# Second group's router work moved behind the bus, one mixer product moved ahead of the router logits, keys copied by ScalarE

## The edit

ScalarE copies the keys of group 0 (VectorE did). On VectorE, `neg_mean(3)` and the scores of group 0 stand ahead of `router_hidden(0)`; the steps of group 1's router and the low parts of the bus weights stand later, and `gated_context` of both groups stands sooner. On TensorE one mixer product of tile 1 stands ahead of `router_logits(0)`, and group 1's router products stand later. On ScalarE the order of `exp_arc(0)` and `take_probs(0)` is exchanged, and group 1's router exponentials stand later. GpSimd begins the low parts of `W_fc` after `probs` and not after the gates.

```diff
@@ gpsimd
-            pool.wait_ge(s["gate_ready"], 1)
+            pool.wait_ge(s["probs_ready"], 1)
             wf_low(0)
@@ scalar
             take_q(0)
+            take_k(0)
...
             exp_router(0)
+            take_probs(0)
             exp_arc(0)
-            take_probs(0)
             wf_high(3)
...
-            router_hidden(1)
             layernorm(0)
...
-            exp_router(1)
             exp_arc(1)
             take_row(0)
             exps(1)
+            router_hidden(1)
             take_v(1)
...
                 hid_high(i)
+                if i == 0:
+                    exp_router(1)
@@ tensor
             values(0)
+            pe.wait_ge(s["h0_ready"], 4)
+            mixer(0, 0, [1])
             router_logits(0)
...
             pe.wait_ge(s["h0_ready"], NT)
+            arc_logits(0)
             mixer(0, 0, [0])
-            arc_logits(0)
-            mixer(0, 0, [1])
+            mixer(0, 1, [1])
             transpose_x(4)
...
             arc_transpose(0)
-            mixer(0, 1, [1])
-            router_up(1)
             mixer(0, 1, [2])
             mixer_end(0)
             queries_keys(1)
-            router_logits(1)
             arc_logits(1)
+            router_up(1)
             mixer(1, 0, [3])
...
                 mlp_up(i)
+                if i == 0:
+                    router_logits(1)
@@ vector
-            def take_k(g):
-                dve.wait_ge(s["qk_ready"], g + 1)
-                v.tensor_copy(ks[:, group_span(g)], ps_qk[g][2 * DH:4 * DH, :]).then_inc(s["k_taken"], 1)
...
             scan(0, 0)
-            take_k(0)
             scan(0, 1)
             h0_add(3)
             h0_stats(3)
             h0_moments(3)
             h0_var(3)
+            neg_mean(3)
+            max_scores(0)
+            shift_scores(0)
             router_hidden(0)
-            max_scores(0)
-            neg_mean(3)
-            shift_scores(0)
             h0_add(4)
...
             dve.wait_ge(s["xt_act"], NT)
-            route_of(1)
             arc_probs(0)
+            gated_context(0)
+            gated_arc(0)
             bus_low(0)
             bus_low(1)
-            gated_context(0)
-            gated_arc(0)
             scan(1, 0)
-            router_hidden(1)
-            scan(1, 1)
+            route_of(1)
             dve.wait_ge(s["b_in"], 16)
             rms_arg(0)
+            scan(1, 1)
             rms_arg(1)
             mixer_out(0)
...
-            router_shift(1)
             arc_shift(1)
             take_mean(0)
...
+            router_hidden(1)
             probs_factors(1)
             make_probs(1)
+            router_shift(1)
+            square_of(0)
+            square_of(1)
             router_sums(1)
             router_gates(1)
-            square_of(0)
+            square_of(2)
+            gated_context(1)
             gated_arc(1)
-            square_of(1)
-            square_of(2)
             hid_low(2)
             square_of(3)
-            gated_context(1)
             square_of(4)
```

## The program it belongs to

```python
route_in = xn.mean(axis=1)                                  # per image
logits = silu(route_in @ router_w1) @ router_w2 + router_b2
probs = softmax(logits)                                     # p_medium, p_full = probs[:, 1], probs[:, 2]
_, ys = scan(ema_step, 0, xh)                               # ssm_out, along the tokens of an image
a1, a2 = softmax(q1 @ k1.T * sc), softmax(q2 @ k2.T * sc)
slr_out = ((a1 - slr_lam * a2) @ v) @ slr_wo
mixed = ssm_out + (p_medium + p_full) * slr_out
mixed[:, -1:] += p_full * arc_ctx                           # attention of the last token to 64 landmarks
out = concat([mixed, xn]) @ mix_w
out = residual + rms(out, w_norm_out)
summary = out.mean(axis=1) @ bus_compress                   # the bus: per image, added to all its tokens
out = out + 0.1 * (softmax(..) @ (summary @ bus_publish)) @ bus_expand
h = h + out
h = h + spikes(square(relu(layernorm(h) @ W_fc.T)) @ W_proj.T)
```

## The kernel as it stood

| | |
|---|---|
| time, median of 3 runs | 85.46 us (85.31 to 85.69) |
| profiled execution: its time, its span | 85.18 us, 83.5 us |
| granted TensorE clock, mean over the span | 0.993 |
| TensorE matmul busy | 75.8 us (91%) |
| VectorE busy | 64.0 us (77%) |
| ScalarE busy | 51.0 us (61%) |
| GpSimd busy | 45.3 us (54%) |
| chain that ended last | PE 49%, DVE 31%, issue 7%, ACT 4%, DMA 4%, POOL 2% |

### One profiled run, no edit

How to read it: one execution, slowest core, us unless ns; L and a number is a source line. 1 busy time by engine, 2 the same in 40 slices (tenths; PEclk the granted TensorE clock), 3 DMA queues, 4 the chain that set the end, 5 groups by cost and what they waited for, 6 DMA issues and landing times.

```text
span 83.5 us, 1920 instructions
## 1 busy us (share of the span) xinstructions
PE 75.8 (91%) x648; PEld 63.4 (76%) x648; DVE 64.0 (77%) x210; ACT 51.0 (61%) x134; POOL 45.3 (54%) x94
## 2 busy tenths in 40 slices
PE   4989999999995999999999999899999999999700
PEld 2269987996674677787678788699989899999600
DVE  0266957956999889968968885649939999999990
ACT  1658753778795488669342989599558519940000
POOL 7569999760002306958999089880985202760000
PEclk9999999999999999999999999999999999999997
DMA  1999993899200000000000000000000020200211
GB/s 12 316 364 399 417 432 137 232 424 377 69 0 0 12 8 0 0 0 0 8 0 0 0 0 0 0 0 8 0 0 4 0 59 0 67 0 0 59 53 53
DMA packets 3126, 7.32 MB, mean 88 GB/s; under 512 B 513, under 2 KB 1581, under 8 KB 2861
## 3 DMA queue, kind: packets, MB, share of 16 engines
q1 hardware_dynamic: 2709, 6.96, 22.7%
q10 hardware_dynamic: 408, 0.24, 1.0%
HBM read 6.43 MB, written 0.59 MB: 84 GB/s over the span
## 4 chain that ended last, share of the span: by engine, by line
PE 49%; DVE 31%; issue 7%; ACT 4%; DMA 4%; POOL 2%; DVEq 1%
PE bank L1021 9%; DVE xhat L1539 7%; PE bank L871 4%; PE bank L877 4%; PE bank L863 4%; DMA patches_and_w<-patches_w_dram 4%; PE bank L896 3%; PE bank L1030 3%; PE bank L1104 3%; PE bank L1110 2%; PE bank L1105 2%; PE bank L902 2%; DVE xhat L1535 2%; DVE ssm L1325 2%; DVE xhat L1570 2%
## 5 line engine op out<-in xcount | busy, mean ns | idle before, releaser
L544 POOL TENSOR_TENSOR pw_lo<-square,pw_hi 128x360 fp32r<-128x360 f32 (+1 forms) x10 | 8.2, 820 | 8.7 <-DVE square L1516 8.6
L842 PE MATMUL bank<-wp_lo,pw_hi 128*120 128x256 f32 (+1 forms) x40 | 11.4, 286 | 0.0
L843 PE MATMUL bank<-wp_hi,pw_lo 128*120 128x256 f32 (+1 forms) x40 | 11.2, 280 | 0.0
L844 PE MATMUL bank<-wp_hi,pw_hi 128*120 128x256 f32 (+1 forms) x40 | 11.2, 279 | 0.0
L1104 PE MATMUL bank<-f_hi,wf_lo 128*128 128x360 f32 (+1 forms) x32 | 9.8, 318 | 0.1
L1105 PE MATMUL bank<-f_hi,wf_hi 128*128 128x360 f32 (+1 forms) x32 | 9.2, 299 | 0.0
L495 POOL TENSOR_TENSOR rs<-ve,minus_half 120x2 f32<-120x2 f32 (+1 forms) x5 | 3.5, 702 | 9.8 <-DVE ve L1278 9.8
L729 ACT ACTIVATE relu<-bank 128x360 f32<-128x360 f32 (+1 forms) x16 | 6.5, 409 | 2.5 <-PE bank L1110 2.5
L734 ACT ACTIVATE pw_hi<-relu 128x360 fp32r<-128x360 f32 (+1 forms) x16 | 7.1, 445 | 0.5
L531 POOL TENSOR_TENSOR wf_lo<-patches_and_w,wf_hi 128x512 fp32r<-128x512 f32 x4 | 5.4, 1371 | 3.3 <-DVE gate L1393 3.3
L843 PEld LDWEIGHTS bank<-wp_hi,pw_lo 128*120 128x120 f32 (+1 forms) x40 | 7.1, 178 | 0.0
(11 more groups left out here) (190 smaller groups left out, 215.1 us busy)
## 6 DMA issues: line engine op xcount, KB each, us to landing
patches_and_w<-patches_w_dram SPq DMA_DIRECT2D x5, 308.0 KB, 4.6
patches_and_w<-w_fc_dram SPq DMA_DIRECT2D x1, 1024.0 KB, 5.0
patches_and_w<-w_proj_dram SPq DMA_DIRECT2D x1, 1024.0 KB, 7.7
pack_c<-pack_c_dram SPq DMA_DIRECT2D x1, 832.0 KB, 8.2
patches_and_w<-patches_dram SPq DMA_DIRECT2D x2, 324.0 KB, 5.9
pack_b<-pack_b_dram SPq DMA_DIRECT2D x1, 513.5 KB, 6.8
pack_a<-pack_a_dram SPq DMA_DIRECT2D x1, 384.0 KB, 6.0
out_dram<-a SPq DMA_DIRECT2D x3, 120.0 KB
```

The costliest lines, as they stand in the source:

```text
L544: g_.tensor_tensor(hid_lo[:, m, group_span(g)], square[:, i % NBUF, 0:G_TOKENS[g]], hid_hi[:, m, group_span(g)].bitcast(F32), ALU.subtract ...
L842: mm(out, left[0], right[1], start=start, stop=False)
L843: mm(out, left[1], right[0], start=False, stop=False)
L844: return mm(out, left[0], right[0], start=False, stop=stop)
```

## Forecast, written ahead of the run

From 20 to 46 us TensorE and VectorE were taken to set the end in turn, each waiting for the other. Bus 0.3 us sooner, early part and MLP about cancelling: 85.46 to 85.15 us, range 84.6 to 85.7.

## On the chip

Faster: a run takes 0.62% less time than it did.

The changed kernel takes 84.86 us (median of 13 runs, 84.41 to 85.25) against 85.46 us before (13 runs). The ratio is 0.9938 with a 95% interval of 0.9918 to 0.9958, which is 0.53 us of 85.46 (0.36 to 0.70); the two medians differ by 0.60 us. The forecast was 85.15 us, 84.6 to 85.7. The profiled execution of the changed kernel took 84.6 us, with a span of 82.9 us and a mean granted TensorE clock of 0.985.

A forecast was written before the change was run, and what follows sets the result against it.

The forecast's parts named there:

- The early part: Ahead of group 0's norm: mixer_end(0) starts about 0.5 us sooner, gain expected lost, mixer_out(0) stays near 37.73.
- the removal of the router's shift: VectorE ahead of group 0's bus mean: the shift begun at 40.31 goes; the mean comes about 0.3 us sooner.
- The bus 0.3 us sooner: Group 0's bus mean, at 41.13 before, comes about 0.3 us sooner, and all up to mlp_up follows it.
- The MLP of group 0 about even: The removed 0.37 us wait ahead of mixer_end(1) and some 0.4 us waiting ahead of context(1) about cancel.
- the counter-term: Ahead of context(1): probabilities are copied later and TensorE waits some 0.4 us for them.
- The relu of the second product: ScalarE holds the relu of 48.62 behind exp_router(1) until about 49.4; its wait growing was the strongest way to slower.
- The order of the scores: neg_mean(3) makes VectorE wait 0.69 us for GpSimd; router hidden step follows scores, bus products near 27.4 instead of 26.72.

The follow-up runs named there:

- The first group's part: Kernel before with keys on ScalarE, scores ahead of group 0's hidden step, mixer product ahead of router logits, GpSimd released by probabilities: 85.63 us against 85.51, ratio 1.0004.
- the second group's part: Kernel before with group 1's route sums, hidden step, shift and logits behind the bus and its gated context sooner: 84.98 us against 85.51, ratio 0.9938.

## Afterwards

### Why the prediction was right, and which steps were off

The main cause of the measured 0.53 us is the second group's gated context standing sooner on VectorE. It takes away TensorE's 0.37 us wait ahead of the second group's last mixer product. Moved alone in the kernel before (with the gated arc behind it), it brings 0.34 us (ratio 0.9960, 0.9936 to 0.9984). With it put back late in the changed kernel nothing of the 0.53 us was left (1.0041, 1.0013 to 1.0068). The second cause is the second group's router leaving the path ahead of the bus: with the context and the router's shift alone the ratio was 0.9909 (0.9878 to 0.9939). Its size is open: the intervals overlap, and the traces, by when the last results start, give 0.35 us for the context alone, 0.54 with the shift and 0.49 for the whole change. The first group's part, which is most of the diff's early lines, brought nothing by itself (1.0004, 0.9977 to 1.0031), and the second group's part without it gave the same ratio as the whole change, 0.9938.

Direction and range held: 0.3 us less was forecast, 0.53 us was measured. Several terms behind the sum did not hold, and that their errors largely cancelled is luck. The forecast took the bus as the gain and the MLP as even. Measured, the bus brought 0.69 us, the router logits among the MLP products took 0.43 us, the context gave 0.41 us back, and 0.19 us was lost at the second group's norm. Point by point, with times counted from the start of the first group's queries and keys on TensorE:

- **The early part lost again before the norm.** The forecast said that TensorE would reach the first group's last mixer product 0.5 us sooner, that ScalarE would reach the norm's squares no sooner, that VectorE would have other work ahead of the norm, and so that the norm would gain nothing. With the first group's part alone TensorE was 0.41 us sooner there and the norm's first product on VectorE 0.12 us later, as forecast. But only half of the reason held: ScalarE began the squares 0.41 us sooner too, and it was VectorE that held the norm, still at the second group's hidden step. In the whole change the norm's first product came 0.25 us sooner and the bus mean 0.69, because VectorE no longer had that hidden step between the second group's scans. The forecast credited the removal of the router's shift alone.
- **The bus 0.3 us sooner.** This term was mis-sized: it measured 0.69. With the context and only the router's shift moved it was 0.21; the remaining 0.48 belongs to the rest of the second group's router (its route sums, hidden step and TensorE products), which was not split further.
- **The MLP of group 0 about even.** The sum held (0.68 us ahead at the first MLP product, 0.66 at the second group's last mixer product) but the counter-term was another. The forecast had TensorE wait 0.4 us for the second group's attention probabilities; that wait did not occur. The second MLP product came 1.52 us after the first and not 1.09, so 0.43 us of the lead was lost, because the second group's router logits now stand ahead of it on TensorE. The forecast had no term for them. That the two are of a size is luck. The relu of the second product did stand behind the router's exponential on ScalarE, but began at 48.88 us where 49.4 was forecast, and TensorE did not wait for it.
- **What the forecast missed.** Between the second group's last mixer product and its bus mean 0.19 us were lost. VectorE's argument of the norm's power was ready at 54.12 us (53.97 and 0.15) but GpSimd began the power only at 54.99; before, 0.08 us lay between them. GpSimd's list has two low parts of MLP products ahead of the power, and the first of them waits for a square that stands behind the sooner context on VectorE. So this is a price of the sooner context: in the five kernels that have it, GpSimd began the power 0.86 to 0.88 us after its argument, with the context alone too, and in the three that do not, 0.08 to 0.09. With the context alone 0.20 us was lost on this stretch, and with it put back late nothing. A remedy was not tried.
- **The order of the scores.** The forecast saw VectorE's wait for GpSimd's power (0.80 us measured) and the later bus products (27.4 us forecast, 27.10 measured). With the keys put back on VectorE the kernel took 0.8% more than the changed one, so ScalarE's copy pays for this order, and the two about cancel.

Adding the terms as the forecast did hides one thing that the runs show: the terms are not independent. With the context late, the 0.69 us by the bus were all there and nothing was gained. The router logits among the MLP products took 0.43 us of them. When TensorE reached the second group's context products 0.15 us was left, and VectorE began the late context, behind its square, 0.08 us sooner than before. In that run the gated arc also stood behind the context and not ahead of it, which by an estimate from its rows cost 0.28 us at the next mixer product; so that this kernel was slower than before, and not equal to it, is put down to the arc.

### What to carry to other kernels

This is one kernel, so these are things to try first. Before several steps in a hand-ordered kernel are moved together, look for the wait on the bottleneck engine that stands farthest down the chain, and move the step that ends it alone first: here that took two lines and brought two thirds of the time. Time gained upstream counts only if the step that the bottleneck engine next waits for is also sooner. Work taken off one engine's list ahead of a stage needs a place where the bottleneck engine does not meet it: the router's products behind the bus cost TensorE 0.43 us among the MLP products. And a step moved forward pushes back what it passes: the sooner context made GpSimd's power 0.87 us late for its argument.

### What the runs showed of the hardware that was not expected

Two scans of 128x360 in a row on VectorE started 0.82 us apart, and the next instruction began 1.61 us after the first scan did (21.00 to 22.61). With a key copy of 0.54 us between them the next instruction began 2.31 us after (21.09 to 23.40): the copy started 0.93 us after the first scan, the second scan 0.46 us after the copy, and the next instruction 0.92 us after the second scan. So the copy's removal freed 0.70 us, more than the copy's own time, because each scan also gave way to its successor sooner. Why it does is not shown here.

The start of the queries and keys of group 0 varied by 0.80 us between profiled executions (20.04 to 20.84) although nothing ahead of it was changed. Differences of some tenths between two spans say little here; distances counted from that start to the last results agree with the timed ratios of the seven kernels to within 0.25 us.
